# Max scores from four 64-row products, causal and unmasked side by side in the two row halves of TensorE

**Profiler page.** One profiled execution on the slowest core, in us unless ns is written; L12 is line 12 of the kernel. 1 busy time (PEld: TensorE's weight loads), 2 busy tenths in 40 slices (PEclk: granted clock), 3 DMA queues, 4 the chain that ended last, 5 costly groups with the idle time before them and its releaser, 6 DMA issues. The chain is left out here.

```text
span 852.2 us, 13620 instructions
## 1 busy us (share of the span) xinstructions
PE 790.0 (93%) x4108; PEld 407.0 (48%) x4109; DVE 443.1 (52%) x653; ACT 408.6 (48%) x847; POOL 235.3 (28%) x269
## 2 busy tenths in 40 slices
PE   1988979999999999999999989999899999999993
PEld 0544442333343433434353336656566666665662
DVE  4567876777768776887767113553222222222220
ACT  1342426777767666667767862222233333333331
POOL 5563441211113120221212220056222222222222
PEclk9998998999999998999999999999999999999998
DMA  8277376332323434223340105885223233222221
GB/s 239 96 188 215 121 187 164 96 86 71 83 53 94 121 96 101 60 71 89 89 101 3 58 1 173 283 277 190 89 35 48 44 43 47 46 43 45 48 43 18
DMA packets 62448, 84.23 MB, mean 99 GB/s; under 512 B 8512, under 2 KB 49216, under 8 KB 62400
## 3 DMA queue, kind: packets, MB, share of 16 engines
q1 hardware_dynamic: 51712, 70.23, 29.7%
q0 software_dynamic: 7152, 9.34, 6.8%
q10 hardware_dynamic: 3536, 4.08, 1.6%
HBM read 51.96 MB, written 31.66 MB: 98 GB/s over the span
## 5 line engine op out<-in xcount | busy, mean ns | idle before, releaser
L713 DVE TENSOR_REDUCE maxes<-ps 128x2 f32<-128x1024 f32 (+3 forms) x256 | 255.4, 1022 | 93.1 <-PE ps L1164 60.7
L541 ACT ACTIVATE arena<-ps 128x512 f32<-128x512 f32 (+3 forms) x512 | 252.0, 520 | 107.8 <-PE ps L1176 92.6
L1317 PE MATMUL ps<-arena 128*128 (+1 forms) x440 | 206.8, 593 | 0.0
L1176 PE MATMUL ps<-arena 98*128 98x512 bf16 (+3 forms) x512 | 171.2, 350 | 14.1 <-ACT arena L541 6.9
L1161 PE MATMUL ps<-arena 96*128 96x512 bf16 (+3 forms) x512 | 142.7, 349 | 3.5 <-DVE maxes L713 2.3
L1176 PEld LDWEIGHTS ps<-arena 98*128 98x128 bf16 x512 | 48.5, 98 | 158.5 <-ACT arena L541 131.5
L873 DVE SCALAR_TENSOR_TENSOR arena<-arena,ps 128x512 f32<-128x512 f32 x55 | 37.8, 687 | 161.2 <-ACT arena L606 161.2
L1190 PE MATMUL ps<-arena 128*32 128x512 f32 (+3 forms) x1024 | 116.1, 525 | 2.6 <-issue 1.2
L1070 POOL DMA_INDIRECT out<-arena x39 | 60.6, 1553 | 179.8 <-ACT arena L617 176.8
L1317 PEld LDWEIGHTS ps<-arena 128*128 128x128 f32 x440 | 78.4, 190 | 57.0 <-issue 54.1
L1331 PE MATMUL ps<-arena 128*128 (+1 forms) x440 | 104.2, 380 | 0.8 <-ACT arena L611 0.8
(11 more groups left out here) (132 smaller groups left out, 641.1 us busy)
## 6 DMA issues: line engine op xcount, KB each, us to landing
stacks<-arena SPq DMA_DIRECT2D x32, 384.0 KB, 2.6
arena<-stacks SPq DMA_DIRECT2D x64, 192.0 KB, 3.5
arena<-in_We SPq DMA_DIRECT2D x24, 512.0 KB, 5.6
arena<-stacks SPq DMA_DIRECT2D x64, 128.0 KB, 3.5
arena<-routed_rows SPq DMA_DIRECT2D x39, 129.0 KB, 2.1
arena<-stacks SPq DMA_DIRECT2D x64, 64.0 KB, 3.7
routed_rows<-pad SPq DMA_DIRECT2D x9, 387.0 KB, 4.6
xall<-in_x SPq DMA_DIRECT2D x4, 512.0 KB, 9.0
```

Of the source, the lines that this page charges most:

```text
L541: act.activation(prob[:, v % 4, h, q0:SEQ], ps[:, b_bank(b, g, h)[0], q0:SEQ], ACT.Exp, scale=SCALE).then_inc(exp_done, 1)
L713: dve.tensor_reduce(maxes[:, r, y, 2 * pair:2 * pair + 2, qt], ps[:, slot:slot + 2, 0:keys], AX, ALU.max).then_inc(a_maxed, 1)
L1176: pe.matmul(ps[:, bank, q0:SEQ], stk[0:STACKED, g, 2 * y + 1, h, P * j:P * j + P], stk[0:STACKED, g, 2 * y, h, q0:SEQ], start=True, stop=T ...
L1317: mm = pe.matmul(ps[:, 1 + 2 * m + r % 2], xT[:, r % 2, k], w13[:, e, m, k], start=k == 0, stop=k == KT - 1)
```

**Timings so far.**

- median of 3 executions: 855.55 us (854.07 to 858.92)
- profiled execution: time, span: 854.23 us, 852.2 us
- mean granted clock of TensorE: 0.983 of full speed
- TensorE busy: 790.0 us, 93% of the span
- VectorE busy: 443.1 us, 52%
- ScalarE busy: 408.6 us, 48%
- GpSimd busy: 235.3 us, 28%
- row-maximum reductions (L713): 256, 255.4 us busy
- exponentials (L541): 512, 252.0 us busy
- key scores (L1176): 512, 171.2 us busy
- max products (L1161) and masks (L1164): 512 and 256, 142.7 and 51.2 us busy
- value products (L1190): 1024, 116.1 us busy

**Computes.**

```python
x = x + tanh(g_xattn) * attention(layernorm(x), ctx_512)
x = x + tanh(g_ffn) * experts(layernorm(x))

def attention(x, c):                       # 4 x 512 x 256, 4 x 512 x 128; 16 heads of 16
    q, k, v = heads(x @ Wq + bq), heads(x @ Wk + bk), heads(x @ Wv + bv)
    att = einsum('bhqd,bhkd->bhqk', q, k) / 4
    y = softmax(where(causal, att, -inf)) @ v
    qc, kc, vc = heads(x @ Wcq + bcq), heads(c @ Wck + bck), heads(c @ Wcv + bcv)
    y = y + softmax(einsum('bhqd,bhkd->bhqk', qc, kc) / 4) @ vc
    return y @ Wp + bp
```

**Change tried.** The max products contract four of the six slots (64 rows): the causal ones use rows 0 to 63, the unmasked ones rows 64 to 127. Both kinds for one pair of heads are issued interleaved as one quad, over four banks, once a round, behind the second key score and in front of the value products. The mask, one product over 128 rows before, becomes two over 64 rows. The stacks of the cross attention are laid out anew: four slots in rows 64 to 127, two in rows 0 to 31, the maximum in rows 32 and 33, rows between filled with constants; their key scores contract 128 rows. GpSimd fills the constant rows in twelve pieces between the projections' splits.

```diff
+MAIN = 4 * HD
+MAX_AT = (HD * SLOTS, HALF // 2)
+        FILLS = [((MAX_AT[0], MAX_AT[0] + 2), g, 1, ONE_PAIR) for g in range(G)]
+        FILLS += [((MAX_AT[1], HALF), g, 3, ONE_PAIR) for g in range(G)]
+        FILLS += [((MAX_AT[1], HALF), g, 2, 0.0) for g in range(G)]
...
+        def stack_rows(y):
+            return slice(0, P) if y else slice(0, MAX_AT[0] + 2)
+        def main_rows(y):
+            return slice(HALF, P) if y else slice(0, MAIN)
...
-            def unit_max(u, r, k):
-                y, qt, pair, keys = a_unit(k)
-                dve.wait_ge(a_scores, 16 * u + k + 1)
-                slot = A_BANK + 2 * (k % 2)
-                dve.tensor_reduce(maxes[:, r, y, 2 * pair:2 * pair + 2, qt], ps[:, slot:slot + 2, 0:keys], AX,
+            def quad_max(u, r, n):
+                qt, pair = a_quad(n)
+                dve.wait_ge(a_cross, 8 * u + n + 1)
+                dve.tensor_reduce(maxes[:, r, 1, 2 * pair:2 * pair + 2, qt], ps[:, A_BANK + 2:A_BANK + 4, :], AX,
+                                  ALU.max).then_inc(a_maxed, 1)
+                dve.wait_ge(a_self, 8 * u + n + 1)
+                dve.tensor_reduce(maxes[:, r, 0, 2 * pair:2 * pair + 2, qt], ps[:, A_BANK:A_BANK + 2, 0:P * qt + P], AX,
                                   ALU.max).then_inc(a_maxed, 1)
...
-            def score_unit(u, b, g, k):
-                y, qt, pair, keys = a_unit(k)
-                pe.wait_ge(a_maxed, AMAX0 + 16 * u + k - 1)
-                slot = A_BANK + 2 * (k % 2)
+            def score_quad(u, g, n):
+                qt, pair = a_quad(n)
+                keys = P * qt + P
+                pe.wait_ge(a_maxed, AMAX0 + 16 * u + 2 * n)
                 for s in range(2):
-                    h = 2 * pair + s
-                    mm = pe.matmul(ps[:, slot + s, 0:keys], stk[0:ROWS, g, 2 * y, h, P * qt:P * qt + P],
-                                   stk[0:ROWS, g, 2 * y + 1, h, 0:keys], start=True, stop=bool(y))
-                    if not y:
-                        mm = pe.matmul(ps[:, slot + s, keys - P:keys], ident_b[:], causal_b[:], start=False, stop=True)
-                mm.then_inc(a_scores, 1)
+                    h, own, cross = 2 * pair + s, ps[:, A_BANK + s], ps[:, A_BANK + 2 + s]
+                    tok = slice(P * qt, P * qt + P)
+                    pe.matmul(own[:, 0:keys], stk[main_rows(0), g, 0, h, tok], stk[main_rows(0), g, 1, h, 0:keys],
+                              start=True, stop=False)
+                    mm = pe.matmul(cross, stk[main_rows(1), g, 2, h, tok], stk[main_rows(1), g, 3, h], start=True, stop=True)
+                    if s:
+                        mm.then_inc(a_cross, 1)
+                    pe.matmul(own[:, keys - P:keys], ident_b[0:HALF], causal_b[0:HALF], start=False, stop=False)
+                    mm = pe.matmul(own[:, keys - HALF:keys], lower_b[:], causal_b[0:HALF, 0:HALF], start=False, stop=True)
+                mm.then_inc(a_self, 1)
...
                         key_scores(b, g, v, 0)
+                        key_scores(b, g, v, 1)
                         if not (last and g >= 2):
-                            score_unit(G * b + g + 2, ahead_b, ahead_g, 2 * v)
-                        key_scores(b, g, v, 1)
+                            score_quad(G * b + g + 2, ahead_g, v)
...
                         key_scores(b, g, v, 2)
-                        if not (last and g >= 2):
-                            score_unit(G * b + g + 2, ahead_b, ahead_g, 2 * v + 1)
                         key_scores(b, g, v, 3)
```

More of the change, by code:

```diff
@@ L40 @@
 SLOTS = 6
-ROWS = HD * SLOTS
-STACKED = ROWS + 2
+HALF = P // 2
+MAIN = 4 * HD
+MAX_AT = (HD * SLOTS, HALF // 2)
 SCALE = float(HD) ** -0.5
@@ L88, in build @@
         causal_b = sb("causal_b", [P, P], BF16)
+        lower_b = sb("lower_b", [HALF, P], BF16)
         before = sb("before", [P, P])
@@ L122, in build @@
         ONE_PAIR = float(np.uint32(0x3F803F80).view(np.float32))
-        stk_pairs = arena[ROWS:STACKED, 0:G * 4 * G * SEQ // 2].rearrange("p (s y t w) -> p s y t w", s=G, y=2, t=2)
-        def key_ones(half):
-            return stk_pairs[:, 2 * half:2 * half + 2, :, 1].rearrange("p s y w -> p (s y) w")
+        stk_words = arena[:, 0:G * 4 * G * SEQ // 2].rearrange("p (s t w) -> p s t w", s=G, t=4)
+        FILLS = [((MAX_AT[0], MAX_AT[0] + 2), g, 1, ONE_PAIR) for g in range(G)]
+        FILLS += [((MAX_AT[1], HALF), g, 3, ONE_PAIR) for g in range(G)]
+        FILLS += [((MAX_AT[1], HALF), g, 2, 0.0) for g in range(G)]
         prob_words = cut(4 * G * SEQ)
@@ L249, in build @@
         max_in = [sem(f"max_in{g}") for g in range(G)]
-        a_scores = sem("a_scores")
+        a_cross, a_self = sem("a_cross"), sem("a_self")
         a_maxed, AMAX0 = ahead("a_maxed", 2)
@@ L303, in parts_written, with unit_ahead @@
             return 16 * len(range(r, splits, SPLIT_RING))
+        def stack_rows(y):
+            return slice(0, P) if y else slice(0, MAX_AT[0] + 2)
+        def main_rows(y):
+            return slice(HALF, P) if y else slice(0, MAIN)
         def part(t, p):
             return p if t % 2 == 0 else 2 - p
-        def units_ahead(b, i):
-            return (2 * i, 2 * i + 1) if b >= BATCH - 2 and i < 8 else ()
+        def unit_ahead(b, i):
+            return b >= BATCH - 2 and i < 8
         def key_tile(v):
@@ L322, in b_bank, with a_quad @@
             return B_BANK + h % 2, 2
[L324 to L328, removed]
+        def a_quad(n):
+            return QT - 1 - n // 2, n % 2
         JOBS = [("max", 0), ("prev", "y"), ("prev", "yt0"), ("prev", "yt1"), ("prev", "z0"), ("y", 0, 1), ("prev", "z1"),
@@ L359, in _ @@
             sp.sem_inc(mrow_out, MROW0)
+            PAIRS = (((0, 0, 0), (2 * HD, 1, 0), (4 * HD, 0, 2)), ((0, 1, 1), (2 * HD, 1, 1), (4 * HD, 0, 2)))
             def load_stack(b, g, types=range(4)):
                 for t in types:
[L363 to L371, removed]
+                    for n, (at, start, step) in enumerate(PAIRS[t % 2]):
+                        row = at if t < 2 else (HALF + at if n < 2 else 0)
+                        dst = stk[row:row + 2 * HD, g, t].rearrange("p h q -> p (h q)")
+                        src = stacks[b, t, start, :, G * g:G * g + G].rearrange("d h q -> d (h q)").unsqueeze(1)
+                        if step:
+                            src = stacks[b, t, start::step, :, G * g:G * g + G].rearrange("s d h q -> d s (h q)")
+                        else:
+                            src = src.to_broadcast([HD, 2, G * SEQ])
+                        sp.dma_start(dst, src).then_inc(stack_in[g], 16)
             def max_rows_out(u, r):
@@ L382, in max_rows_in @@
                 for y in range(2):
-                    sp.dma_start(stk[ROWS:STACKED, g, 2 * y].rearrange("o h (t q) -> o (h t) q", t=QT),
+                    sp.dma_start(stk[MAX_AT[y]:MAX_AT[y] + 2, g, 2 * y].rearrange("o h (t q) -> o (h t) q", t=QT),
                                  maxrows[u, y].rearrange("c s q -> s c q")).then_inc(max_in[g], 16)
@@ L399, in _ @@
                     if (b, n) == (BATCH - 1, 5):
+                        sp.wait_ge(ones_rows, len(FILLS))
                         max_rows_in(0, 0)
@@ L676, in projections_batch @@
                         middle_rows(0, 0)
-                    for k in units_ahead(b, i):
-                        unit_max(b - 2, b - 2, k)
+                    if unit_ahead(b, i):
+                        quad_max(b - 2, b - 2, i)
                     bank = ps[:, MM_BANK + (len(OUTPUTS) * b + i) % MM_RING]
@@ L768, in attention_batch @@
                         if not (last and g >= 2):
-                            unit_max(G * b + g + 2, g % 2, 2 * v)
-                            unit_max(G * b + g + 2, g % 2, 2 * v + 1)
+                            quad_max(G * b + g + 2, g % 2, v)
                         if v == 1 and not (last and g == G - 1):
@@ L929, in _ @@
                 pool.tensor_scalar(dst[:], src[:], 1.0, None, ALU.mult).then_inc(consts_ready, 1)
+            pool.memset(lower_b[:], 0.0).then_inc(consts_ready, 1)
+            pool.wait_ge(consts_ready, 12)
+            pool.tensor_copy(lower_b[:, HALF:P], ident[0:HALF, 0:HALF]).then_inc(consts_ready, 1)
             pool.iota(pad[:, DM:DM + 1].bitcast(I32), pattern=[[0, 1]], base=TOK, channel_multiplier=1).then_inc(pad_ready, 1)
@@ L948, in _ @@
             pool.wait_ge(rstd_step, 2)
-            for half in range(2):
-                pool.memset(key_ones(half), ONE_PAIR).then_inc(ones_rows, 1)
-                pool.wait_ge(ones_rows, half + 1)
             for s in range(NSPLIT * BATCH):
@@ L963, in _ @@
                 pool.tensor_tensor(low, rest[:, s % REST_RING], parts[:, r, 1], ALU.subtract).then_inc(split_low, 1)
-            pool.wait_ge(ones_rows, 2)
+                if s < len(FILLS):
+                    (lo, hi), g, t, value = FILLS[s]
+                    pool.wait_ge(split_low, s + 1)
+                    pool.memset(stk_words[lo:hi, g, t], value).then_inc(ones_rows, 1)
```

(31 more changed lines are left out.)

**Effect.** Change in run time: +2.7%.

The changed kernel takes 880.19 us (median of 4 executions, 878.33 to 882.09) against 857.23 us of the kernel before (median of 4). The ratio is 1.0272, 95% interval 1.0228 to 1.0317: it is slower by 23 us. The time lies in the forecast range, 9 us under the forecast itself.

A forecast was written before the change was run, and what follows sets the result against it. The loop between key scores and exponentials through two banks was taken as the bound; the quad added to it makes rounds about 3.5 us, 2.5 us a group, +35 us over fourteen groups: 889 us forecast, range 864 to 928.

The forecast's parts named there:

- The full round: Attention loop of key scores and exponentials: 1.72 + 0.31 + 0.5 + 1.0, about 3.5 us, up from 3.05.
- The halves were expected to run at once: Max products on the two row halves run together, saving about half their TensorE time; if not, about 930 us.
- Two full reductions behind one quad: VectorE's two 1.22 us reductions, all four banks in use, take about 3.1 us with the quad, fitting into 3.5.
- 2.5 us a group: Loss per group of four heads: five full-width rounds lose about 0.45 us each, three short ones 0.1 each.
- fourteen groups: +35 us: The loss of 2.5 us a group, taken over the fourteen groups that carry quads, adds 35 us.
- strongest rival: Loop has slack, TensorE's columns decide; 7,000 hidden columns a group (about 2.5 us) return: 820 us; faster by over 0.5%: 0.14.
- fills and reloads stay off the path, within 3 us: Filling the constant rows and reloads were claimed not to set the kernel's time, within 3 us.

**Why the prediction was right, and where it was not.**

The forecast was 889 us (+34 us), slower at 0.81, from one reasoning: TensorE's high busy share hides a loop, so less TensorE work buys nothing and moving it into the loop costs time. Measured were 880.19 us, +23. The direction and the mechanism were right. That the number came within 9 us hides two misses of 5 us each, which both made the forecast too high.

- **The cause of the slower time is the place of the max products, and this is shown.** Key scores have two banks, so each waits for the exponential two heads back, and between the third key score of one round and the second of the next TensorE has two gaps. Before, one pair of max products stood in each. The change puts all of them behind the second key score, where nothing has to be waited for any more and every product delays the next exponentials. With the max products cut by head, the kernel took 852.75 us with one half in each gap and 878.16 us with both halves in front of the value products, all else equal: 25 us for the place. The kernel before, with only its max products moved to that place, took 915.47 us, 60 us more than before.
- **The full round was forecast at 3.5 us, up from 3.05, and is 3.42.** The forecast added 1.72 us from the third key score to the second of the next round, 0.31 to the end of that one, 0.5 for the quad (the four max products and their masks) and 1.0 for the value products. Measured in the same round of the changed kernel were 1.56, 0.33, 0.54 and 0.99 us. The quad takes up to 0.70 us where all its products are 512 wide.
- **The halves were expected to run at once.** They do: products on rows 0 to 63 and on rows 64 to 127 start together, both at 316.59 us, and the second unmasked product follows the first after 0.23 us. The Trainium skill, page "TensorEngine Tiling (Array Packing)", section "Key Properties", says that different tiles can load weights and multiply in parallel; here the trace agrees. TensorE's busy time fell by 19 us, up to 10 of them perhaps by records that are missing, and it bought nothing: with both gaps filled the row halves gave a full round of 3.06 us, as before, and the stretch of the fourteen groups took 352.1 us, before 348.3. The full round is set by the two waits for ScalarE's exponentials.
- **Two full reductions behind one quad were expected just to fit.** They do: with the reductions cut to 64 keys VectorE lost 88 us of work between 200 and 400 us, and the fourteen groups took 380.7 us instead of 378.3. The kernel was 4 us faster (876.34) by an earlier start of the attention.
- **"2.5 us a group" is right for a group that does nothing else: +2.46 us.** Cut into eight stretches, each from the value products of one round to those of the next, the five full-width ones lose 2.24 us (forecast 2.25) and the three with narrower key tiles 0.22 (forecast 0.3). Singly they were not as forecast: the full ones lose 0.21 to 0.59 us each, and of the three others one loses 0.46 and two gain 0.14 and 0.10.
- **The step that failed in the sum is "fourteen groups: +35 us"; they took 30.0.** All fourteen were counted alike, but three also carry the output projection and two the router. In the stretches with this extra work TensorE is the limit (4.21 us busy in a stretch of 4.21 us), so there the saved columns came back as time: 4.17, 4.21 and 4.14 us became 3.91, 3.92 and 3.89. Groups with the projection grew by 1.5 to 1.6 us and those with the router by 1.6 to 1.7, which is about 4.5 of the 5 us. The prediction had such a limit only as its strongest rival, for the whole attention; there it priced 7,000 hidden columns at 2.5 us a group, and at the 0.21 us that it read for 512 columns they are 2.9 us.
- **The other step that failed is "fills and reloads stay off the path, within 3 us".** The attention starts 5.1 us earlier. Before, two fills of GpSimd, 7.11 us together for two rows, ran beside VectorE's four normalisations, which took 7.92 us. The change cuts the fills up and moves them to a later time, between GpSimd's splits of queries and keys into bf16 parts, and the normalisations take 1.38 us. The kernel before with this alone changed showed the same 1.38 us and a start of the attention 4.2 us earlier. The rows of the first 20 us in the trace of the kernel before show it, and the prediction did not read them.

The Trainium skill, page "SBUF — State Buffer", section "Who interferes with whom", says that VectorE in its two-port modes and GpSimd need the same pair of ports, that one of them holds it for a whole instruction, and that `tensor_scalar`, the instruction of the normalisations, can enter such a mode. The trace agrees that one waits for the other: beside a fill the first of the four alone took 3.68 us, and with none all four took 1.38 us. Which mode it was in, the trace does not show.

**What to carry to other kernels.**

A TensorE that is 96 to 98% busy isn't the bound if its work stands in gaps of a loop: write down, for one round, which start waits for which end, and see whether the round equals that chain before counting columns. In this loop independent products cost nothing in front of an instruction that had to wait longer anyway, and their time was added behind the last wait; here the same halves gave 852.75 us in two gaps and 878.16 us behind them. When several products are grouped so that they can run side by side, keep the group small enough to go on filling every gap. Do not take one round or one group for all of them: where other work stood in the round, TensorE was the limit after all, and the same change gained 0.26 us there. Compare a round with the same round of the other kernel. Look also at what a change does to the first microseconds, where one long instruction of another engine can hold back the first step of everything.

**What the runs showed of the hardware.**

- A fill of two rows costs GpSimd as much as one of 32: 1024 words a row on 2 rows took 0.95 us, on 32 rows 0.94 us.

```profile
22.05 0.95 POOL L978 MEMSET arena<- 2x1024 f32 x1
...
35.65 0.94 POOL L978 MEMSET arena<- 32x1024 f32 x1
```

- Going from 98- or 128-row products to 64-row ones costs about 0.1 us: the product behind a 512-column key score starts 0.32 us after it (312.37 to 312.69), against about 0.22 us between two key scores. The same 0.32 us lies between a key score and the 32-column value products in the kernel before.
- One full quad (2 unmasked, 2 causal 384- or 512-wide products and 4 mask pieces) takes 0.59 to 0.70 us of the round. Four unmasked products on 96 rows, one behind the other, took 0.96 us until the value products began (308.77 to 309.73, in the kernel before with its max products moved behind the second key score).
